# Scatter-add by source node into four DRAM tables instead of eight, in a four-layer graph network

## What was changed

The number of tables goes from `U` to `U // 2`. Column `u` is added into table `u % 4`, and a table's semaphore rises twice a group, so a pair of stores waits for the stores four places back. The waits stay in number and place. The zero fills at the start of the kernel, the spare row's store and the final adds all loop over the tables, so there are four of each in place of eight.

```diff
-SCATTERS = U
+SCATTERS = U // 2
...
                 for u in range(U):
                     if u % 2 == 0:
                         for j in range(u, u + 2):
-                            pool.wait_ge(k.scattered_in[j], 16 + 16 * (SLOTS * r + s))
+                            pool.wait_ge(k.scattered_in[j % SCATTERS], 16 + 16 * (2 * (SLOTS * r + s) + j // SCATTERS))
                         pool.sem_inc(k.paced, 1)
                     if u == U - 1:
                         pool.sem_inc(k.out_free[(s + SLOTS - 1) % SLOTS], 1)
-                    nc.gpsimd.indirect_dma_start(k.scattered[u][:, :], bass.IndirectOffsetOnAxis(k.s_idx[:, s, u:u + 1], 0),
-                                                 k.s_out[:, s, u, :], None, compute_op=ALU.add).then_inc(k.scattered_in[u], 16)
+                    nc.gpsimd.indirect_dma_start(k.scattered[u % SCATTERS][:, :], bass.IndirectOffsetOnAxis(k.s_idx[:, s, u:u + 1], 0),
+                                                 k.s_out[:, s, u, :], None, compute_op=ALU.add).then_inc(k.scattered_in[u % SCATTERS], 16)
...
                 for j in range(SCATTERS):
-                    pool.wait_ge(k.scattered_in[j], 16 + 16 * k.groups * (w + 1))
+                    pool.wait_ge(k.scattered_in[j], 16 + 32 * k.groups * (w + 1))
```

## What the kernel has to compute

```python
def _L2_gnn_ref(edge_index, edge_type, ent_embed, rel_embed, edge_norm):
    num_nodes = ent_embed.shape[0]
    src = edge_index[1]
    dst = edge_index[0] % num_nodes
    msg = (ent_embed[src] + rel_embed[edge_type]) * edge_norm[:, None]
    out = jax.ops.segment_sum(msg, dst, num_segments=num_nodes)
    return out

edge_index = jnp.stack([src, dst])     # of the whole network
...
h = jnp.maximum(_layernorm(x, axis=-1), 0.0)
x = x + _L2_gnn_ref(edge_index, edge_type_500, h, L2_gnn_rel_embed, edge_weight)
```

## Where the time went without the edit

| | before |
|---|---|
| three runs | 18127.0, 18163.44, 18136.8 us |
| the profiled execution | span 18116.2 us, which is also its time from first to last instruction; mean granted TensorE clock 0.596 |
| scatter stage (stores of L961) | first store at 12121.4 us, last at 15415.2 us |
| busy from 13200 to 16000 us (2800 us) | PE 2087.56, DVE 1251.46, ACT 267.02, POOL 2019.14 us; granted clock 0.52 |
| POOL over the whole span | 12590.6 us busy (69%) |
| L961 POOL, indirect stores | 1664, busy 2789.1 us, idle before 557.5 us |
| L1145, L1151, loading and adding the tables | first load 15424.1 us, last add starts 15632.1 us |
| DMA in 13600 to 15400 us | loads (hardware queue) 29.5%, stores (software queue) 27.0% of 16 engines |

### Its profile

How to read it: one execution, slowest core, us unless ns; L and a number is a source line. 1 busy time by engine, 2 the same in 40 slices (tenths; PEclk the granted TensorE clock), 3 DMA queues, 4 the chain that set the end, 5 groups by cost and what they waited for, 6 DMA issues and landing times. The chain is left out here.

```text
span 18116.2 us, 165579 instructions
## 1 busy us (share of the span) xinstructions
PE 9179.6 (51%) x54683; PEld 8278.5 (46%) x54683; DVE 4623.3 (26%) x6452; ACT 1179.5 (7%) x2737; POOL 12590.6 (69%) x11666
## 2 busy tenths in 40 slices
PE   1733333333353333333334333348888887277777
PEld 1733333333333333333333333348888887266666
DVE  1511112111111111211112111145545454233333
ACT  0000001000010000100001000000000000011112
POOL 0177775777757777677774777758888888077776
PEclk9955555555555555555555555555555555588888
DMA  4011111111111111111111111135555555244443
GB/s 77 12 26 26 26 26 26 26 26 26 26 32 26 26 26 26 36 26 26 26 26 31 26 26 26 26 73 118 117 119 119 117 119 102 93 119 119 119 118 97
DMA packets 1010283, 1030.95 MB, mean 57 GB/s; under 512 B 662177, under 2 KB 735035, under 8 KB 1009025
## 3 DMA queue, kind: packets, MB, share of 16 engines
q0 software_dynamic: 559360, 436.96, 15.5%
q1 hardware_dynamic: 450849, 593.13, 10.7%
HBM read 913.49 MB, written 118.30 MB: 57 GB/s over the span
## 5 line engine op out<-in xcount | busy, mean ns | idle before, releaser
L402 POOL DMA_INDIRECT more<-table,idx_slot x8320 | 8080.4, 971 | 3098.6 <-issue 2533.6
L428 PE MATMUL ps<-work,more 128*64 128x128 f32 (+1 forms) x16640 | 3802.5, 422 | 6925.6 <-DMA more<-table,idx_slot 6925.6
L428 PEld LDWEIGHTS ps<-work,more 128*64 128x64 f32 (+1 forms) x16640 | 3396.8, 227 | 7330.4 <-DMA more<-table,idx_slot 7330.4
L961 POOL DMA_INDIRECT scattered<-work,x x1664 | 2789.1, 1676 | 557.5 <-issue 492.2
L447 DVE TENSOR_TENSOR acc<-acc,ps 64x128 f32 (+1 forms) x1040 | 291.8, 281 | 9074.1 <-PE ps L428 9074.1
L1311 POOL DMA_INDIRECT x<-u_table,idx_slot x1664 | 1683.1, 1012 | 683.8 <-issue 499.1
L1017 PEld LDWEIGHTS ps<-rel_parts,acc 125*128 125x128 bf16 x19968 | 1669.5, 173 | 594.8 <-issue 324.0
L1017 PE MATMUL ps<-rel_parts,acc 125*128 125x64 bf16 x19968 | 1536.7, 248 | 560.2 <-DVE acc L1079 340.6
L454 DVE TENSOR_TENSOR work<-row_f,rel 128x1024 f32<-128x1024 f32 x1248 | 1516.2, 1215 | 111.7 <-issue 72.9
L1019 PE MATMUL ps<-x 128*128 128x64 f32 x3328 | 1157.6, 451 | 0.0
L1365 PEld LDWEIGHTS ps<-x 128*128 128x128 f32 x3328 | 862.4, 332 | 227.0 <-issue 194.2
(11 more groups left out here) (156 smaller groups left out, 5310.8 us busy)
## 6 DMA issues: line engine op xcount, KB each, us to landing
more<-table,idx_slot POOLq DMA_INDIRECT x8320, 2.5
x<-dst_pad SPq DMA_DIRECT2D x208, 512.0 KB
x<-src_pad SPq DMA_DIRECT2D x208, 512.0 KB
more<-type_pad SPq DMA_DIRECT2D x208, 512.0 KB
x<-in_dst SPq DMA_DIRECT2D x207, 512.0 KB
scattered<-work,x POOLq DMA_INDIRECT x1664
x<-u_table,idx_slot POOLq DMA_INDIRECT x1664
x<-in_edge_attr SPq DMA_DIRECT2D x207, 128.0 KB
```

Of the source, the lines that this page charges most:

```text
L402: nc.gpsimd.indirect_dma_start(rows[:, s, u, 0:64], None, table, bass.IndirectOffsetOnAxis(k.idx_slot[:, s, u:u + 1], 0)).then_inc(gathere ...
L428: ins = nc.tensor.matmul(ps[0:width, s, 0:P], rows[:, s, u, 0:width], oh[:, s % 2, u, :], start=u == 0, stop=u == U - 1)
L961: nc.gpsimd.indirect_dma_start(k.scattered[u][:, :], bass.IndirectOffsetOnAxis(k.s_idx[:, s, u:u + 1], 0), k.s_out[:, s, u, :], None, comp ...
```

## A guess before measuring

GpSimd was taken to bound the scatter stage, with 1664 indirect stores filling about 3.3 ms. 18137 us, minus 105 for folding, plus 175 for stalls, gave about 18205 us, 8 times in 10 between 18035 and 18420 us.

## On the chip

The kernel now needs 0.54% more time.

The kernel with four tables takes 18239.19 us in the median of four runs (18224.91 to 18250.57), the one with eight 18142.98 us (18127.0 to 18163.44): the ratio is 1.0054, with a 95% interval of 1.004 to 1.0068. That is 96 us or half a per cent slower; 18205 us was forecast. The profiled executions have spans of 18236.0 and 18116.2 us, so their difference, 119.8 us, has to be found between the two traces.

The account below looks back on a forecast made before the run.

Parts of the forecast that it names:

- Folding the tables back, 26.1 us each, four fewer: Final adds: folding costs 19.3 + 6.8 = 26.1 us a table, one after the other; four fewer give minus 105 us.
- The zero fills are hidden: Start of the kernel: the zero fills that go are hidden early in the kernel, so no gain was counted.
- An even store waits for the one three places back, and the loads make it late: Scatter stage: the awaited store started 5.6 us earlier; landing takes about 4.5 us outside the loads, near 6.3 us beside them.
- the 4.5 that was read from VectorE's release: Scatter stage, outside the loads: a store lands about 4.5 us after its start, which fits inside 5.6 us.
- forecast 6.3: Scatter stage, beside three 512 KB broadcast loads a group: a store lands near 6.3 us after its start.
- The loads move some 7 us against the stores, onto the second store, for which the fifth waits: Scatter stage: the nearer wait moves VectorE's release and the loads some 7 us later, onto the group's second store.
- 0.85 us of stall a group: Scatter stage: estimated stall of 0.6 to 1.2 us a group, about 0.85; over 208 groups plus 175 us.

## Review

### Why the sum came out near the time, and two of its terms did not

The cause of the slowdown is the nearer wait in the scatter stage. With eight tables kept and only the waits moved to the stores four places back, the kernel took 18474 us against 18138, and its stage 3625 us against 3294. With four tables it took 3637. Two savings, of 143 us at the start and 105 us at the end, take back most of that loss of 344 us, and 96 us slower remain in the medians. The prediction, 18137 less 105 plus 175, about 18205 us, missed the 18239 us by only 34. That is luck in part, because two of its errors cancel: a term of -143 that it had put at nothing, and a stage loss of 344 that it had put at 175.

**Folding the tables back, 26.1 us each, four fewer: right.** First to last add took 182.0 us with eight tables and 77.7 with four, and the time behind the last store fell by 105.6 us.

**The zero fills are hidden: wrong.** The prediction put their removal at nothing, as "hidden early in the kernel". Nobody waits there for their landing, but issuing them is on the path: SyncE was 293 us at 24 fills and 151 us at 12, the next block of code begins behind the last issue, and the first counting matmul came at 236.9 us and not 379.5. The kernel with eight tables and near waits had it at 379.3 us again.

**An even store waits for the one three places back, and the loads make it late: right in kind.** Outside the loads a store landed 3.2 us after its start, not the 4.5 that was read from VectorE's release; the store of that reading landed after 3.4 us, and the release came 1.3 us behind. Beside the loads the latest landed after 7.0 us, forecast 6.3. The sum had neither the 0.76 us from a landing to the start of the store that waits, nor the 1.5 us by which the late store is itself longer; the latter is in its landing and also in the distance of three stores, 7.1 us instead of 5.6. The wait follows from these: 7.0 + 0.76 - 7.1, about 0.7 us for the third store of a group, where the trace has 0.79 on average. With the loads cut from 1536 to 640 KB a group the gaps between stores fell from 201 to 5 us and the kernel to 18039 us. With each store waiting for its own table alone, four places back, they fell to 25 us and the kernel to 17988 us. So it takes both: a landing made late by loads, and a pair's wait that reaches only three places back. The Trainium skill says in "DMA: Bandwidth & Descriptors", section "Issuing engines are not separate DMA queues", that DMAs started by different engines run on the same 16 DMA engines and interleave. The traces agree: with four tables the three stores that meet the loads (the eighth, and the first and second of the next group) landed after 7.0, 6.6 and 4.9 us, the others after 3.1 to 3.4.

**The loads move some 7 us against the stores, onto the second store, for which the fifth waits: the shift was right, the place wrong.** VectorE's is_equal, a comparison over 128x1024 elements behind which the loads go out, started 6.2 us after a group's first store with eight tables and 13.9 us with four; the loads went out 9.3 and 16.9 us after that first store, so 7.6 us later. But the latest to land was the eighth store and not the second of the next group, and the third of the next group waited for it: 164 us of gaps stood there and 30 us ahead of the fifth. With the is_equal done twice the loads went out 2.0 us later still, the second store was late, and 335 us of gaps stood ahead of the fifth, the place that was forecast.

**0.85 us of stall a group: too small by half.** It was 1.65 us (343.6 over 208). Of this, 0.95 us were gaps, near the forecast, though with the two omissions named above; 0.70 us were stores that took longer, for which the sum had no term. In 206 of the 208 groups a store starts while VectorE compares 128x1024 elements; it is held and ends 1.38 us after that operation in the median (1.37 to 1.51), in every kernel here. With eight tables the store that met it started 1.13 us after it on average, with four 0.59 us, so more of the operation's 2.1 us was still to come; that is 112 of the 146 us. The Trainium skill says in "GPSIMD Engine Reference", section "8. Key points", that GpSimd shares its SBUF interfaces with VectorE, with contention for VectorE instructions in a 2-port perf mode or with two SBUF inputs. The traces agree as far as the two inputs go: the is_equal has two SBUF inputs, while 206 stores that started inside the reduction behind it (L1095, one input) took their usual time. But two inputs are not the only case. Stores that started inside the TENSOR_SCALAR operations ahead of the is_equal (L1075 and L1079, one large input each) were held too, by up to 0.5 us, 42 of the 345 us with four tables; whether these ran in such a mode, no run here shows.

**The two parts are not two causes that add up.** That was the theory ahead of the experiments, and it fell. The release of VectorE was moved to the fourth and to the sixth store, and the operation that holds the stores was doubled; the kernels took 18232, 18241 and 18228 us, and gaps and lengthened stores together made 534, 546 and 553 us, against 546 with four tables as they were. In the last of them the lengthening of the stores fell by 135 us and the gaps rose by 142. What fits this is a closed chain, read from one turn of the timeline with four tables: the waiting store starts (at 13211.49 us), the next one starts 1.86 us later, and its landing releases VectorE 3.74 us after that (13217.09); the is_equal starts 3.64 us later (13220.73), behind it the loads go out 3.08 us later (13223.81), and they make a store late, for which a store waits and starts 5.44 us later (13229.25). The five steps, 1.86 + 3.74 + 3.64 + 3.08 + 5.44, are the 17.76 us of that turn; the mean of a group was 17.5 us, against 15.8 with eight tables. While the chain closes, a store that is held less only waits longer. It is broken where no store waits for a late one: with smaller loads (16.6 us a group) or with waits four places back (16.3 us). That the sum of both parts stays is shown by the five kernels with near waits of pairs; that this chain is the reason is read from the traces and was not separately forced. With waits four places back the lengthening fell by 73 us too: the store that met the is_equal started 0.81 us after it on average and not 0.59, which is 46 us over 208 groups; why it did stays open, and so do the other 27 us.

### What to carry to other kernels

When a rotation of buffers is made shorter, count the distance from the issue to the nearest wait in its worst form (here three stores, 5.6 us, or 7.1 with the held one among them, for a rotation of four, since a pair waited at once). Hold it against the landing time while other loads are running, 7.0 us here plus 0.76 to start again, and not against the quiet one of 3.2. A wait for a pair at once shortens the rotation by one place: four tables with a wait of each store for its own table took 17988 us, 251 us less than with the pair's wait and 0.8% less than eight tables. Eight tables with such single waits were not run. And DMAs for which nobody waits can still be on the path through the time that it takes to issue them, if the block that issues them has to end.

### What the runs showed of the hardware beyond the forecast

- An indirect store on GpSimd (1.557 us usually) that started inside VectorE's is_equal (two SBUF inputs, 2.1 us) ended 1.38 us after that operation in the median, up to 1.9 us late, 206 stores in each kernel. It is the one operation in which it starts that counts: with a second, equal one right behind, it was not held again. Inside the TENSOR_SCALAR operations (L1075, L1079) stores were held by up to 0.5 us; inside the reduction (L1095) by nothing.
- GpSimd's sequencer runs well ahead of the running store. With eight tables VectorE was released at 13206.22 us, while the store that stands behind the release in the program began at 13217.20; with four tables at 13217.09, and that store at 13221.16. A nearer wait thus also delays whatever is signalled behind it.
- Issuing a DMA can take long: a zero fill of 32 KB behind one of 3125 KB took SyncE 34.4 us to issue (42.7 us the first time), where each load of the scatter stage took 0.3 to 0.4 us. The queue meanwhile moved 91 GB/s, at which the large fill takes some 35 us by estimate; that the issue waits for the large fill is read from these two figures and was not tested.
